# Other homes for three buffers of a two-layer kernel, a later first expert tile, and the second head's first query product behind the first output product

**Trace summary.** How to read it: one execution, slowest core, us unless ns; L and a number is a source line. 1 busy time by engine, 2 the same in 40 slices (tenths; PEclk the granted TensorE clock), 3 DMA queues, 4 the chain that set the end, 5 groups by cost and what they waited for, 6 DMA issues and landing times. The chain is left out here.

```text
span 2085.7 us, 35305 instructions
## 1 busy us (share of the span) xinstructions
PE 1924.8 (92%) x12488; PEld 1694.8 (81%) x12488; DVE 1386.1 (66%) x3518; ACT 1033.7 (50%) x2094; POOL 772.2 (37%) x735
## 2 busy tenths in 40 slices
PE   6999999955599999999999999999999999998898
PEld 5768686734489988988998899889889988997787
DVE  6577777767557666756666666667567656756676
ACT  4353535332245555555554555555555555555444
POOL 1323232246712353143333323531433333236764
PEclk9999999976899999999999999999999999999999
DMA  7430403063232221141112114211121241111231
GB/s 279 182 132 1 132 1 121 1 207 127 101 94 67 63 78 44 55 145 55 44 55 75 50 48 125 84 44 57 55 64 44 72 139 44 55 44 39 58 112 46
DMA packets 126043, 168.88 MB, mean 81 GB/s; under 512 B 14880, under 2 KB 94512, under 8 KB 125616
## 3 DMA queue, kind: packets, MB, share of 16 engines
q1 hardware_dynamic: 112608, 132.92, 20.6%
q0 software_dynamic: 12448, 33.59, 4.8%
q10 hardware_dynamic: 816, 0.14, 0.1%
HBM read 101.58 MB, written 65.01 MB: 80 GB/s over the span
## 5 line engine op out<-in xcount | busy, mean ns | idle before, releaser
L2046 DVE TENSOR_TENSOR ptl<-score_banks,pth 128x512 fp32r<-128x512 f32 (+3 forms) x432 | 257.8, 621 | 233.0 <-ACT pth L1345 232.7
L1327 ACT ACTIVATE prob<-prob,negmax 128x128 f32<-128x128 f32 (+15 forms) x256 | 307.7, 1202 | 121.3 <-DVE prob L1991 120.6
L1011 PE MATMUL bank<-pth,vh 128*128 128x256 f32 x1088 | 314.8, 289 | 23.6 <-DVE ptl L2046 23.4
L1011 PE MATMUL bank<-ptl,vh 128*128 128x256 f32 x1088 | 308.0, 283 | 0.0
L1011 PE MATMUL bank<-pth,vl 128*128 128x256 f32 x1088 | 308.0, 283 | 0.0
L956 PE MATMUL score_banks<-kh,qh 128*128 128x512 f32 (+3 forms) x640 | 272.7, 426 | 17.9 <-DVE prob L1991 13.2
L1345 ACT ACTIVATE pth<-score_banks 128x512 fp32r<-128x512 f32 (+3 forms) x432 | 221.1, 544 | 127.9 <-PE score_banks L997 123.9
L1991 DVE TENSOR_SCALAR_CACHE_REDUCE prob<-score_banks,negmax 128x512 f32<-128x512 f32 (+3 forms) x384 | 248.9, 648 | 46.7 <-PE score_banks L958 13.2
L1548 POOL DMA_DIRECT2D scratch_slot_y<-ym x128 | 71.0, 555 | 551.8 <-ACT ym L1381 541.4
L2046 DVE TENSOR_TENSOR ptl<-bank,pth 128x512 fp32r<-128x512 f32 (+3 forms) x208 | 119.5, 574 | 187.9 <-ACT pth L1345 187.8
L956 PE MATMUL score_banks<-kl,qh 128*128 128x512 f32 (+3 forms) x640 | 236.6, 370 | 0.0
(11 more groups left out here) (405 smaller groups left out, 4247.0 us busy)
## 6 DMA issues: line engine op xcount, KB each, us to landing
w1T<-in_L_ffn_gate_up_proj SPq DMA_DIRECT2D x128, 192.0 KB, 2.5
scratch_slot_x<-zero SPq DMA_DIRECT2D x64, 256.0 KB, 2.2
xr<-scratch_slot_x SPq DMA_DIRECT2D x128, 128.0 KB, 3.1
scratch_slot_y<-ym POOLq DMA_DIRECT2D x128, 128.0 KB, 2.8
w2T<-in_L_ffn_down_proj SPq DMA_DIRECT2D x128, 96.0 KB, 2.6
scratch_khi<-khi SPq DMA_DIRECT2D x16, 256.0 KB, 2.8
scratch_klo<-klo SPq DMA_DIRECT2D x16, 256.0 KB, 2.5
scratch_vhi<-vhi SPq DMA_DIRECT2D x4, 1024.0 KB, 5.6
```

Of the source, the lines that this page charges most:

```text
L1011: last = nc.tensor.matmul(ps[OB][:, 0:HPP * P], v[:, b, :], pt[:, b].rearrange("p i q -> p (i q)"), start=(b == 0 and x == 0), stop=(b == ...
L1327: nc.scalar.activation(row, row, ACT.Exp, bias=negmax[:, w % 2:w % 2 + 1], scale=-1.0, accum_out=rowsum[:, t % 4, i:i + 1]).then_inc(p_rea ...
L2046: V.tensor_tensor(ptl[:, at, i, :], turn_bank(w, g)[:, 0:n * P].rearrange("p (b q) -> p b q", q=P), pth[:, at, i, :].bitcast(F32), ALU.sub ...
```

**Starting point.**

| What | Value |
|---|---|
| time, median of 3 runs | 2082.71 us (2082.52 to 2084.97) |
| profiled execution, its own time | 2087.54 us |
| its span | 2085.7 us |
| PE busy | 1924.8 us (92%) |
| DVE / ACT / POOL busy | 1386.1 / 1033.7 / 772.2 us |
| scatter instructions on POOL (L1517) | 64, from 487.2 us to 568.8 us |
| load of the first scattered rows (L613) | issued at 573.1 us |

**Computes.**

```python
x = L0_attn_u                                   # (1, 2048, 256)
xn = _layernorm(x)
x = x + _L0_attn_ref(xn, ...) * _silu(_L0_ffn_ref(xn, ...))   # state-space layer, quantised gate
xn = _layernorm(x)
s = _L1_attn_ref(xn, Wq, Wk, Wv, Wo)
g = _silu(_L1_ffn_ref(xn, gate_weight, gate_up_proj, down_proj))
x = x + s * g

def _L1_attn_ref(x, Wq, Wk, Wv, Wo):            # H = 16 heads, KVH = 4, HD = 128, S = 2048
    q = rope((x @ Wq) per head); k = rope((x @ Wk) per key head); v = x @ Wv
    scores = einsum('bkgqd,bksd->bkgqs', q, k) * HD ** -0.5 + causal
    out = einsum('bkgqs,bksd->bkgqd', softmax(scores), v)
    return out.reshape(B, S, H * HD) @ Wo

def _L1_ffn_ref(x, gate_weight, gate_up_proj, down_proj):     # E = 64 experts, I = 96, H = 256
    top_v, top_i = top_k(softmax(x @ gate_weight.T), 4)
    top_v = top_v / top_v.sum(axis=-1, keepdims=True)
    # every token: sum over its 4 experts of top_v * (silu(x @ gate.T) * (x @ up.T)) @ w2.T
```

**Patch.** It does four things. (1) The rows to be scattered lie in the place of rows4, which the experts' weights and rows share, and no longer in pth and ptl; ACT's wait in tile 8 goes, and pth and rows4 trade places in SBUF. (2) TILE_AT gives tiles 7 and 8 of the first pass no expert tile; passes 1 and 2 take one more each, at tile 14. The first expert's turn is therefore asked for at the end of tile 8 and not of tile 6. (3) In every pass the query product of head 1 for the next block moves from the middle of tile 1 to its end, behind the output product of tile 0, on PE, on ACT, on DVE in the first pass, and in the list of the shared bank. (4) ACT computes the router's last exponents before its four roundings of xn1T and not after them.

```diff
@@ -260,15 +260,7 @@
         prob = s1b("prob", [P, 2, T])
         s1 = s1b("s1", [P, NT, D])
 
-        expert_in = ExitStack()
-        w1T = sb("w1T", [P, RAW, KD, 2, EI], F32, expert_in)
-        w2T = sb("w2T", [EI, RAW, D], F32, expert_in)
-        xr = sb("xr", [P, RAW, D], F32, expert_in)
-        xT = sb("xT", [P, KD, P], F32, expert_in)
-        expert_in.close()
-
-        rows4 = s1b("rows4", [P, GATHERS, TOP, D])
-        assert GATHERS * TOP * D >= RAW * (KD * 2 * EI + D + D) + KD * P
+        pth = s1b("pth", [P, NT, HPP, P], F32R)
         wdiag = s1b("wdiag", [P, TOP, P])
         assert TOP * P == 2 * D
         wo = wdiag[:].rearrange("p k q -> p (k q)").rearrange("p (i d) -> p i d", i=2)
@@ -286,10 +278,18 @@
         qsum = s1b("qsum", [P, BLK])
 
         qh, ql = s1b("qh", [P, HPP, 2, BLK], F32R), s1b("ql", [P, HPP, 2, BLK], F32R)
-        pth, ptl = s1b("pth", [P, NT, HPP, P], F32R), s1b("ptl", [P, NT, HPP, P], F32R)
-
-        assert HPP * P == D and 2 * FEW == NT
-        xn1_rows = [part[:, FEW:].rearrange("p n i q -> p n (i q)").bitcast(F32) for part in (pth, ptl)]
+        expert_in = ExitStack()
+        w1T = sb("w1T", [P, RAW, KD, 2, EI], F32, expert_in)
+        w2T = sb("w2T", [EI, RAW, D], F32, expert_in)
+        xr = sb("xr", [P, RAW, D], F32, expert_in)
+        xT = sb("xT", [P, KD, P], F32, expert_in)
+        expert_in.close()
+
+        rows4 = s1b("rows4", [P, GATHERS, TOP, D])
+        assert GATHERS * TOP * D >= RAW * (KD * 2 * EI + D + D) + KD * P
+        assert GATHERS * TOP == NT and 2 * FEW == NT
+        xn1_rows = rows4[:].rearrange("p g k d -> p (g k) d")
+        ptl = s1b("ptl", [P, NT, HPP, P], F32R)
 
         mo = xn1T[:].rearrange("p k t -> p (k t)").rearrange("p (n d) -> p n d", d=D)
         l1.close()
@@ -428,7 +428,7 @@
 
             return FIRST if p == 0 else LAST if p == NAP - 1 else MIDDLE
 
-        TILE_AT = [[0] * 7 + [1] * 2 + [2] * 7] + [[1] * 12 + [2] * 2 + [1] * 2 for _ in range(NAP - 2)] + [[1] * 4 + [0] * 12]
+        TILE_AT = [[0] * 9 + [2] * 7] + [[1] * 12 + [2] * (2 + (p < 3)) + [1] * (2 - (p < 3)) for p in range(1, NAP - 1)] + [[1] * 4 + [0] * 12]
         assert sum(map(sum, TILE_AT)) == NSLOT_TILES
 
         def tiles_at(p, t):
@@ -450,6 +450,8 @@
         FINISH = sum(FINISH_AT.values(), [])
         assert sorted(FINISH) == list(range(NT - 1))
 
+        LATE_QUERY = 1
+
         def queries_at(kind, t):
 
             if t < 2:
@@ -461,9 +463,8 @@
 
             jobs = []
             for t in range(NT):
-                jobs += queries_at(kind, t)
-                if t or kind != FIRST:
-                    jobs += [("W", t - 1)]
+                asked, out = queries_at(kind, t), [("W", t - 1)] if t or kind != FIRST else []
+                jobs += out + asked if t == LATE_QUERY else asked + out
             return jobs + ([("W", NT - 1)] if kind == LAST else [])
 
         sides = {kind: make_side(kind) for kind in (FIRST, MIDDLE, LAST)}
@@ -653,7 +654,7 @@
             sp.wait_ge(v_stored, 32 * NPASS)
             for j in range(2):
                 some = slice(j * FEW * P, (j + 1) * FEW * P)
-                sp.dma_start(xn1_rows[j], scratch["xn1"][some].rearrange("(c p) d -> p c d", p=P)).then_inc(xn1_kept, 16)
+                sp.dma_start(xn1_rows[:, j * FEW:(j + 1) * FEW, :], scratch["xn1"][some].rearrange("(c p) d -> p c d", p=P)).then_inc(xn1_kept, 16)
             for c in range(NPASS):
                 load_k(0, c)
                 load_v(0, c)
@@ -1092,7 +1093,7 @@
                         expert_turns(n + 1)
                     for g in range(2, following):
                         scores(p, w0 + HPP, g)
-                    for job in queries_at(kind, t):
+                    for job in queries_at(kind, t) if t != LATE_QUERY else []:
                         next_query(job)
                     if t == NT - 1 and kind != LAST:
                         scores(p, WPP, 0)
@@ -1126,6 +1127,8 @@
                         values(p, t, g)
                     if t == NT - 1 and kind != LAST:
                         scores(p, WPP + 1, 0)
+                    for job in queries_at(kind, t) if t == LATE_QUERY else []:
+                        next_query(job)
                     for n in tile_after(p, t):
                         expert_turns(n)
                     mix(w1)
@@ -1285,10 +1288,10 @@
                 if it == NPASS - 1:
                     meet(act, MEET_L0)
             act.wait_ge(rows_stored, 32 * NPASS)
+            route_exponents(NPASS - 1)
             for b in range(NPASS):
                 tok = slice(b * BLK, (b + 1) * BLK)
                 nc.scalar.activation(xn1h[:, :, tok], xn1T[:, :, tok], ACT.Copy).then_inc(xn1_hi, 1)
-            route_exponents(NPASS - 1)
 
 
             def query_weights(p):
@@ -1384,9 +1387,6 @@
                     w0, w1 = HPP * t, HPP * t + 1
                     tiles, own = tiles_at(p, t), groups(t)
 
-                    if kind == FIRST and t == FEW:
-
-                        act.wait_ge(scattered, 16 * NT * TOP)
                     if t == 0 and kind != FIRST:
                         softmax(p, w1)
                         outputs(-1)
@@ -1516,7 +1518,7 @@
                 for k in range(TOP):
                     pool.indirect_dma_start(
                         scratch["slot_x"][:, :], bass.IndirectOffsetOnAxis(slots[:, n * TOP + k:n * TOP + k + 1].bitcast(U32), 0),
-                        xn1_rows[n // FEW][:, n % FEW, :], None).then_inc(scattered, 16)
+                        xn1_rows[:, n, :], None).then_inc(scattered, 16)
             pool.wait_ge(tables_ready, 6)
 
             def attention_pass(p, kind):
@@ -2096,7 +2098,7 @@
                         move_scores(p, WPP, 0)
                     if t == 1:
                         output_weights()
-                    for job in queries_at(kind, t) if kind == FIRST and t < FEW else []:
+                    for job in queries_at(kind, t) if kind == FIRST and t < FEW and t != LATE_QUERY else []:
                         rotate(dve, V, query_no(p, job), job[1], job[2])
 
                     if own == 1:
@@ -2118,6 +2120,8 @@
                         move_scores(p, w1 + HPP, g)
                     if t == NT - 1 and kind != LAST:
                         move_scores(p, WPP + 1, 0)
+                    for job in queries_at(kind, t) if kind == FIRST and t == LATE_QUERY else []:
+                        rotate(dve, V, query_no(p, job), job[1], job[2])
                 if kind == LAST:
                     outputs_rest(NT - 1)
                     add_heads(NT - 1)
```

**After the run.** Run time went down by 1.5%.

The changed kernel takes 2052.95 us, the median of 4 runs (2051.39 to 2055.49), beside 2083.84 us of the kernel before on the same chip (2082.52 to 2088.32). The ratio is 0.9849, with a 95% interval of 0.9831 to 0.9868, so 31 us are gone. The profiled execution has a span of 2051.2 us against 2085.7 us.

A forecast was written before the change was run, and what follows sets the result against it. The prediction took PE to bound the kernel in most of the attention, with three waits leaving it idle; removing them was to gain 19, 3 and 9 us, so 2082.7 - 31 = 2051.7 us, say 2052 us, likely between 2042 and 2062 us.

The forecast's parts named there:

- The first: First pass, first expert's turn: tiles 7 and 8 go ahead, filling PE's 20.3 us wait for scattered rows; 19 us gained.
- The second: Between the layers: with exponents first, DVE's 4.84 us wait shrinks by 3.5 us; attention and scatter begin sooner, 3 us.
- The third: Every pass: query product moved behind tile 0's output product no longer blocks it; 9 of 18 us of qraw waits gained.
- The strongest way to be slower: Late query product delays tile 2 by 4 us times 8, and thinned first pass gives back 20 us: 2090 us; slower 0.02.

**Why the prediction was right in its number and not in all of its steps.**

The time forecast was 2052 us, and it is 2052.95 us. Three terms were summed, 19, 3 and 9 us. The first holds. The second was too large. The third has the right cause and nearly the right size, but not the make-up that was given for it. That the sum came within 1 us of the measured time is in part luck: what the second term lacked came from a clock that the first and the third had left out.

**The main cause: the first expert's turn no longer stops PE for 20 us. Right, and a little small.** The prediction said that tiles 7 and 8 of the first pass, 22 to 24 us of attention, would fill the wait for the scattered rows, worth 19 us. They took 22.3 us, from 555.66 to 577.95 us, and PE did not wait at the turn, where it had waited 20.3 us. With the later expert tiles alone in the kernel before, the time was 2075.08 us, a ratio of 0.994, and the trace showed 19.5 us gained in the first pass; with only the buffers moved it was 2085.17 us (one run) and PE still waited 20.5 us. So it is the order that counts. In the changed kernel the first pass gained 24.0 us, some 1 us of it by the query product (1.0 us in the trace with that moved alone); the two expert tiles cost 3.1 us later, so the net is about 20 us. The prediction had left out that the long stop also halves the clock. Before, the first 8 us behind the stop ran at a granted clock of 0.50 and 0.78:

```profile
576.00:580.00 4.00, 4.00 (x19) 3.94 (x18) 1.72 (x3) 2.01 (x5) 0.00 (x0) 0.50 0.72 204
580.00:584.00 4.00, 4.00 (x24) 3.45 (x23) 2.70 (x9) 1.07 (x3) 0.00 (x0) 0.78 0.68 213
```

After the change PE has 1.00 throughout that stretch. By the Trainium skill, "TensorE: Matmul & The Clock Gate", What's actually happening, the low clock is the engine's resting state, and activity releases it; this trace agrees, with 0.50 while PE stands and 1.00 some 8 us after it works again.

**The exponents ahead of the roundings: 3 us forecast, 1.0 us measured. This is the step that failed.** The prediction took DVE's wait for the exponents, 4.84 us, let it shrink by 3.5 us and passed this on to the attention almost whole, as if DVE's instructions would keep their length. The wait shrank by 2.9 us, to 1.91 us. But the chain of DVE's instructions that computes the slots, from the first reduction of the router's values to tile_expert, shrank only from 42.2 to 41.2 us (it took 42.2 to 42.7 us in the five other kernels with the old order). These are the rows of POOL's rotations of the first two queries (the first and the last step) and of DVE's last long products, first before and then after the change:

```profile
458.20 1.27 POOL L508 TENSOR_TENSOR qswap<-qraw,rope 64x512 f32<-64x512 f32 x1 [3.80 <-ACT qraw L1305]
...
475.72 1.26 POOL L520 TENSOR_TENSOR ql<-qsum,qh 128x512 fp32r<-128x512 f32 x1
...
476.99 4.63 DVE L1961 TENSOR_TENSOR ohs<-oh,rank 128x1024 f32<-128x1024 f32 x4
...
486.64 0.21 DVE L1967 CAST tile_expert<-rowf 1x128 int32<-1x128 f32 x1
```

```profile
459.57 1.33 POOL L509 TENSOR_TENSOR qswap<-qraw,rope 64x512 f32<-64x512 f32 x1 [3.80 <-ACT qraw L1308]
...
478.77 2.12 POOL L521 TENSOR_TENSOR ql<-qsum,qh 128x512 fp32r<-128x512 f32 x1
...
474.29 7.69 DVE L1963 TENSOR_TENSOR ohs<-oh,rank 128x1024 f32<-128x1024 f32 x4
```

The rotations begin 13.5 us behind the chain's first reduction in both, so they did not move forward with DVE's work, and they take 21.3 us instead of 18.8 us. Before, they had ended when DVE came to its four products into ohs; now DVE comes to them earlier, POOL is still rotating until 480.9 us, and the products grew from 4.63 to 7.69 us. Other instructions of the chain changed too, some longer and some shorter (the four products into oh shrank from 7.95 to 6.20 us in all); together they leave 1.9 us of added length. With POOL held back until the chain was done, the products into ohs took 4.63 us again and the chain 33.1 us, with the DMA engines busier. A wait was taken away on one engine, and most of it came back as slower instructions on the same engine. The Trainium skill, "SBUF — State Buffer", Who interferes with whom, says that a VectorE instruction with two SBUF inputs contends with a GpSimd instruction that reads SBUF, while a reduction on trn2 does not; these runs agree for the products of two SBUF operands, with 7.69 us against 4.63 us. For the long reduction they show nothing, as POOL had stopped before it in each of them (4.42 us). In the profiled pair even the last 1.0 us doesn't show, as the changed run came out of the first layer 1.3 us later (446.00 against 444.70 us at the first reduction); in eight traces that moment lay between 441.3 and 446.4 us.

**The late query product: 9 us forecast, 10 us measured when it was put in alone** (2075.86 us, ratio 0.9953, interval 6 to 13 us). The reason given was that ACT stood some 4 us for POOL's rotation, that PE behind it waited 18.2 us in 8 waits, and that half of this would come back since the product had also filled PE's time. The chain of waits is as said, and so is the product's worth as filler. The half is not: a pass that the clock leaves alone got back a third of what the wait costs, and one of the 8 waits, 2.6 us in the last pass, belongs to a query product that the change doesn't move. With a second buffer for qraw, the tile into which ACT takes a query product for the rotation, which takes the wait away and leaves the product in its place, the kernel gained 28 us. In a pass that the clock leaves alone, the two tiles around it took 15.52 us before, 12.71 us with the two buffers and 14.64 us with the late product. So the wait costs 2.8 us, and the late product gets back 0.9 us: the late place costs the other 1.9 us, of which 1.3 us is PE standing in tile 1 (0.8 us for wol, 0.5 us for s) with nothing to fill the time while DVE makes wol (the low part of the output weights) and adds the heads. With both remedies at once the stretch took 14.69 us and the gain fell to 9 us, which shows that the late place itself costs this.

At 0.9 us a pass the late product would bring 7 us only. The rest is again the clock, which the prediction had not counted; that its 9 us came so near is luck in this part. Before the change, in five of the seven later passes the granted clock fell behind the hole in tile 1, as in pass 2, here in stretches of 4 us, first of the kernel before and then of the changed one:

```profile
922.52:926.52 4.00, 1.80 (x13) 1.63 (x14) 1.32 (x4) 2.33 (x7) 3.67 (x4) 1.00 0.57 158
926.52:930.52 4.00, 4.00 (x21) 3.71 (x20) 1.51 (x5) 1.16 (x4) 3.60 (x5) 0.57 0.14 47
```

```profile
898.60:902.60 4.00, 3.51 (x22) 2.91 (x21) 1.13 (x3) 1.18 (x5) 1.55 (x2) 1.00 0.69 202
902.60:906.60 4.00, 3.88 (x28) 3.39 (x27) 3.11 (x9) 3.08 (x9) 3.40 (x3) 1.00 0.01 3
```

Before, PE is busy for 1.80 of 4 us (it waits 2.22 us for qraw), and the next 4 us run at 0.57. Afterwards it is busy for 3.51 us, and the clock stays at 1.00, in all seven passes. Two passes before the change kept their clock (15.52 and 15.53 us for the two tiles), and five took 16.3 to 17.2 us; all seven after it took 14.6 to 14.7 us. So the late product gains 0.9 us in an undisturbed pass and 1.7 to 2.6 us in the others. How many passes lose their clock is a draw: with the product in its old place and one buffer, two other traces have four and two such passes, and with the product late, or with two buffers, no trace has one.

**The strongest way to be slower did not come.** It was that the late product would hold up tile 2 by its rotation. ACT's waits for the rotation fell from 39.8 to 14.2 us, and of these 9.6 us lie between the layers; in the middle passes POOL is free before the late product reaches it (it waits 2.89 us for qraw in pass 1). A small part of the fear came true in the first pass, where DVE rotates: the late rotation stands ahead of oTl, the low part of the attention's output, and PE waits 4.21 us for that. From the output of tile 0 to that of tile 2 the changed kernel still gains 0.8 us there; the trace with the late product alone loses 0.7 us, with a granted clock of 0.53 from 500 to 504 us, where the changed kernel had 1.00 at its query product.

What stays open: the two parts alone gave 12.5 and 10 us by their ratios, 22 us of the 31 us together. The buffers and the exponents add at most some 4.6 us by the traces, and the intervals (8 to 17 us, and 6 to 13 us) cover what is left, but no run pins it down. Nor was the second buffer for qraw run together with the later expert tiles, which by these numbers should gain more than the late product does.

**What to carry to other kernels.**

When an engine stops for data that another engine takes long to make, look first at whether the consumer can simply be asked for later in the order, and count what fills the wait in us: here 22.3 us of work against a wait of 20.3 us. A wait removed is only a gain if the engine's instructions keep their length, so ask what now runs beside them. And when a chain of a buffer and a slow engine blocks a third one, a second buffer (28 us here) is to be weighed against moving the work (10 us): work that is moved no longer fills the hole where it stood.

**What the runs showed of the hardware that was not expected.**

Behind one and the same wait of some 2.2 us for qraw the granted clock fell in five passes of seven (in pass 2 to 0.57 over the following 4 us), and stayed at 1.00 in the other two of the same run. In the first pass the wait of 2.45 us for ptl was followed by a clock of 0.65 from 552 to 556 us in the changed kernel, and by 1.00 in the kernel before. Such draws, and an end of the first layer that lay between 441.3 and 446.4 us in eight traces, can explain why one pair of traces (34.5 us) and the medians (31 us) differ by more than some of the terms that were judged. Work beside an engine can cost more than a wait: with POOL's rotations beside it, DVE's chain took 41.2 us, and 33.1 us without them.
